# A language-model tower kernel on one core: the output side of the last batch begun inside its own scan, with four accumulator pairs behind it

## The diff under test

The tables of slots become an object, `Behind`, with a density. In the scan of the last batch the output side of the batch before it is packed closer (0.8 slot for each matmul unit where there was 1). In the slots that this leaves at the end of that scan, O of the last batch's own token half 0 is begun for both column halves, up to channel pair 5 (28 matmuls each): column half 0 in `f_ps`, column half 1 in `m_ps` and `x_ps`. Behind the scan, token half 1 is accumulated in `dA_ps` and `hT_ps`; channel pairs 6 and 7 are read from `xcg` in SBUF instead of through DRAM, silu(z) of the last group is read from `z_st`, and turns, scores, W and low-rank products of the two token halves are interleaved by hand. The rows, the turned rows and the statistics have a copy for each token half.

```diff
+BEHIND = Behind((0, 124), 1, (16, 16), (76, 83), (92, 95, 97, 99, 99, 105, 128), (104, 122), (109, 126),
+                ((42, 81), (49, 81)))
+BEHIND_LAST = Behind((0, 106), 0.8, (16, 14), (61, 68), (77, 80, 82, 84, 85, 91, 111), (89, 105), (94, 109),
+                     ((36, 66), (36, 66)))
+EARLY_F, EARLY_MX = 214, 236
+EARLY_SLOT = {}
+for p in range(28):
+    EARLY_SLOT.setdefault(EARLY_F + int(0.8 * p), []).append((0, 0, p // 4 - 1, p % 4))
+    EARLY_SLOT.setdefault(EARLY_MX + int(0.7 * p), []).append((0, 1, p // 4 - 1, p % 4))
...
+        tail_rows_bank = {(0, 0): (f_ps[:, 0, :], f_ps[:, 1, :]), (0, 1): (m_ps[:, :], x_ps[:, :]),
+                          (1, 0): (dA_ps[:, 0, :], dA_ps[:, 1, :]), (1, 1): (hT_ps[:, 0, :], hT_ps[:, 1, :])}
+        tail_turned_bank = (tail_rows_bank[0, 0], tail_rows_bank[1, 1])
+        tail_dense_bank = (tail_rows_bank[0, 0], tail_rows_bank[1, 0])
...
+            def tail():
+
+                tail_pairs(1, 0, range(1, 6))
+                for tp, half in ((0, 0), (0, 1), (1, 0)):
+                    tail_pairs(tp, half, (6, 7))
+                tail_pairs(1, 1, range(-1, 4))
+                tail_turn(0)
+                tail_pairs(1, 1, (4, 5))
+                tail_rank(0)
+                tail_pairs(1, 1, (6, 7))
+                for k in range(4):
+                    tail_dense(0, 0, k)
+                tail_mask_turned(0)
+                tail_low_rank(0, 0)
+                tail_dense(0, 1, 0)
+                tail_turn(1)
+                tail_dense(0, 1, 1)
+                tail_dense(0, 1, 2)
+                tail_rank(1)
+                tail_dense(0, 1, 3)
+                tail_low_rank(0, 1)
+                for k in range(4):
+                    tail_dense(1, 0, k)
+                tail_mask_turned(1)
+                tail_low_rank(1, 0)
+                for k in range(4):
+                    tail_dense(1, 1, k)
+                tail_low_rank(1, 1)
...
             def fill(it, slot):
...
+                if it.last:
+                    for row in EARLY_SLOT.get(slot, ()):
+                        tail_out(*row)
...
             def step(it, s):
                 back = s % 16 == 0 and (it.scan if s else it.scan_before)
                 if back:
                     for half in range(2):
+                        if it.tail:
+                            tail_pairs(1, 0, (half - 1,))
                         y_back(it, s, half)
```

More of the change, by code:

```diff
@@ L30 @@
 SLOTS = 4 * STEPS
[L31 to L38, removed]
@@ L39, with __init__, put, get @@
-RT_SLOT = {4 * (h + 24) + 3: tp for tp, h in HALVES}
-LR_SLOT = {4 * (h + 26) + 18 * half: (tp, half) for tp, h in HALVES for half in range(2)}
+class Behind:
+    def __init__(self, starts, dense, o_gap, norm, scores, low_rank, added, stats):
+        self.at = {}
+        for tp, h in enumerate(starts):
+            for p in range(72):
+                half, kp, m = p // 36, p % 36 // 4 - 1, p % 4
+                self.put("O", h + int(dense * (p + 2 * half)), (tp, half, kp, m))
+            for p in range(32):
+                half, k, m = p // 16, p % 16 // 4, p % 4
+                self.put("W", h + low_rank[half] - o_gap[half] + int(dense * (p % 16)), (tp, half, k, m))
+            for half in range(2):
+                self.put("A_O", h + int(dense * (35 + 38 * half)) + 5, (tp, half))
+                self.put("V_S", h + stats[tp][half], (tp, half))
+                self.put("LR", h + low_rank[half], (tp, half))
+                self.put("V_ADD", h + added[half], (tp, half))
+            for j in range(4):
+                self.put("T", h + norm[0] + j, (tp, j))
+                self.put("A_T", h + norm[0] + j + 6, (tp, j))
+            for m in range(8):
+                self.put("FL", h + norm[0] + 4 + m, (tp, m))
+            for kind, slot in zip(("V_M", "A_RS", "P_RS"), (norm[1], norm[1] + 3, norm[1] + 7)):
+                self.put(kind, h + slot, tp)
+            for kind, slot in zip(("A_FL", "V_SC", "A_EXP", "V_CH", "RT", "A_XM", "A_OUT"), scores):
+                self.put(kind, h + slot, tp)
+    def put(self, kind, slot, what):
+        self.at.setdefault((kind, slot), []).append(what)
+    def get(self, kind, slot):
+        return self.at.get((kind, slot), ())
+    def slots(self, kind):
+        return sorted((slot, what) for (k, slot), rows in self.at.items() if k == kind for what in rows)
@@ L42, with tail_count @@
+TAIL = ([("O", tp, half, kp) for tp, half in ((0, 0), (0, 1), (1, 0)) for kp in range(6)]
+        + [("O", tp, half, kp) for tp, half in ((0, 0), (0, 1), (1, 0)) for kp in (6, 7)]
+        + [("O", 1, 1, kp) for kp in range(8)]
+        + [("W", tp, half, k) for tp in range(2) for half in range(2) for k in range(4)])
+TAIL_Y = [at for at, row in enumerate(TAIL) if row[0] == "O" and row[3] < 6]
+def tail_count(kind, at):
+    return sum(row[0] == kind for row in TAIL[:at + 1])
 E1_SLOT, E2_SLOT, E3_SLOT = 6, (10, 13, 16, 19), 28
@@ L56 @@
 GATHER_AT = 40
[L58 to L64, removed]
 A_ZS = {7: 0, 24: 1, 71: 2, 82: 3, 100: 4, 111: 5, 225: 6, 235: 7}
@@ L69 @@
 A_SP = {slot + 5: gi for slot, gi in D_SLOT.items()}
[L71 to L75, removed]
 V_CONV = A_TAP
@@ L145, in __init__ @@
         self.scan = 0 <= b < nb
-        self.behind = 1 <= b <= nb
+        self.behind = 1 <= b < nb
+        self.last = b == nb - 1
+        self.tail = b == nb
+        self.side = BEHIND_LAST if self.last else BEHIND
         self.ahead = b < nb - 1
@@ L153, in z_tiles @@
         own = {slot: (self.b, tile) for slot, tile in Z_SLOT.items() if tile >= 4} if self.scan else {}
+        if self.last:
+            own = {slot: (self.b, tile) for slot, tile in Z_LAST.items()}
         if self.b == 0:
@@ L169, in fills @@
         if self.behind:
-            rows += [(slot, "m", ("T", b - 1, tp)) for slot, tp in RT_SLOT.items()]
-            rows += [(slot, "x", ("FL", b - 1, tp)) for slot, (tp, m) in FL_SLOT.items() if m == 0]
+            rows += [(slot, "m", ("T", b - 1, tp)) for slot, tp in self.side.slots("RT")]
+            rows += [(slot, "x", ("FL", b - 1, tp)) for slot, (tp, m) in self.side.slots("FL") if m == 0]
+        if self.last:
+            rows += [(EARLY_MX, bank, ("O", b)) for bank in "mx"]
         rows += [(slot, "mx"[z_in_x(tile)], ("Z", bz, tile)) for slot, (bz, tile) in self.z_tiles().items()]
@@ L469, in step @@
                 for slot in range(4 * s, 4 * s + 4):
[L470 to L482, removed]
+                    if it.behind:
+                        for tp, half, kp, m in it.side.get("O", slot):
+                            if m == 0 and kp >= 0:
+                                load_w(bb, 24 * tp + 8 * half + kp, w_o[8 * half + kp])
+                                load_y(bb, tp, half, kp)
+                            elif m == 0 and half == 0:
+                                load_low(bb, tp)
+                        for tp, half, k, m in it.side.get("W", slot):
+                            if m == 0:
+                                load_w(bb, 24 * tp + 16 + 4 * half + k, w_f[4 * half + k])
+                    if it.last:
+                        for tp, half, kp, m in EARLY_SLOT.get(slot, ()):
+                            if m == 0 and kp >= 0:
+                                load_tail(("O", tp, half, kp))
+                            elif m == 0 and half == 0:
+                                load_low(it.b, tp)
                     if it.ahead and slot in X_SLOT:
@@ L511, in step @@
                                   .rearrange("o i p t -> p (o i) t")).then_inc(xcg_loaded, 16)
[L512 to L515, removed]
+                    if not (it.last and g == 3):
+                        ge(sp, yg_done, 4 * G)
+                        sp.nop(nofuse=True)
+                        load_szg(it.b, g, 0)
+                if n == 3 and (it.scan if g else it.scan_before and not it.tail):
                     gp, by = (g - 1) % GROUPS, it.b if g else it.b - 1
@@ L542, in _ @@
             run(step)
+            load_low(NB - 1, 1)
+            for row in TAIL[12:]:
+                load_tail(row)
         @block.gpsimd
@@ L652, in step @@
                 G = GROUPS * it.b + g
-                if it.behind and not it.scan and s < 2:
+                if it.tail and s < 2:
                     add_parts(S)
@@ L666, in step @@
                 for slot in range(4 * s, 4 * s + 4):
-                    if it.behind and slot in P_RS:
-                        second_root(it.b - 1, P_RS[slot])
+                    for tp in it.side.get("P_RS", slot) if it.behind else ():
+                        second_root(it.b - 1, tp)
                     if it.ahead and slot == P_E2:
@@ L696, in _ @@
             run(step)
+            for tp in range(2):
+                second_root(NB - 1, tp)
         @block.tensor
@@ new lines, in tail_pairs, with tail_turn @@
+            def tail_pairs(tp, half, kps):
+                for kp in kps:
+                    for m in range(4):
```

(118 more changed lines are left out.)

197 lines of the change are left out of this document (161 added, 36 removed).

## The computation

```python
h = embed(x)                                   # low-rank token embedding, 8 batches x 512 tokens x 1024
# attention block (a selective state-space scan), on layernorm(h)
x, z = split(layernorm(h) @ in_proj_w)         # 2048 channels each
xc = silu(conv4(x)); dt, Bm, Cm = project(xc)  # 16 states
for t in range(512):                           # per channel and state
    h_t = exp(dt_t * A) * h_t + dt_t * B_t * x_t
    y_t = sum_n h_t[n] * C_t[n]
y = (y + D * xc) * silu(z)
h = h + y @ out_proj_w                         # "O" rows below, kp = 0..7: pairs of 128-channel tiles
# feed-forward block, on layernorm(h)
out = n @ W.T + b                              # "W" rows below
final = low-rank product of n, rank chosen by the highest of 4 gate scores
h = h + out + final
```

## Baseline

| | before |
|---|---|
| median of 3 runs | 4527.73 us (4506.81 to 4531.11) |
| profiled execution | 4522.16 us, span 4520.4 us |
| TensorE matmul busy (PE) | 3796.4 us, 84% |
| VectorE busy (DVE) | 3961.8 us, 88% |
| GpSimd busy (POOL) | 3605.6 us, 80% |
| ScalarE busy (ACT) | 2671.4 us, 59% |
| mean granted TensorE clock | 0.934 of full |

### One profiled run, no edit

The page is one execution under the profiler, slowest core; times in us unless marked ns, Lnnn a source line. Parts: engine busy times, 40 slices in busy tenths (PEclk is TensorE's granted clock), DMA queues, the critical chain, the costliest instruction groups (busy, mean ns, idle before and its releaser), DMA issues.

```text
span 4520.4 us, 53121 instructions
## 1 busy us (share of the span) xinstructions
PE 3796.4 (84%) x15905; PEld 2165.2 (48%) x15905; DVE 3961.8 (88%) x4728; ACT 2671.4 (59%) x4006; POOL 3605.6 (80%) x3084
## 2 busy tenths in 40 slices
PE   7777668898898888888898988888888987978798
PEld 4444445454444544454454544444444544444444
DVE  2788999999999999999999999999999999989910
ACT  2466656666567666666666665666666665665500
POOL 0577889888898889888898888978888888989800
PEclk9788869999999999999999999999999999999999
DMA  5344335464454545454454545555454544544454
GB/s 176 106 143 141 94 104 169 139 192 147 160 182 160 159 152 170 149 181 150 153 189 148 172 141 181 162 168 161 141 171 144 189 146 150 185 144 152 137 164 148
DMA packets 368176, 702.75 MB, mean 155 GB/s; under 512 B 32289, under 2 KB 138929, under 8 KB 367762
## 3 DMA queue, kind: packets, MB, share of 16 engines
q1 hardware_dynamic: 226160, 434.79, 29.5%
q10 hardware_dynamic: 140194, 260.37, 18.0%
q0 software_dynamic: 1536, 4.20, 0.3%
HBM read 573.13 MB, written 126.10 MB: 155 GB/s over the span
## 4 chain that ended last, share of the span: by engine, by line
DVE 27%; PE 26%; POOL 21%; issue 19%; ACT 5%; DMA 1%; ACTq 0%; DVEq 0%; POOLq 0%; SPq 0%
POOL dBx L664 14%; DVE h_sb L1293 12%; DVE y_acc L1113 8%; PE f_ps L831 7%; PE hT_ps L780 6%; POOL y_acc L584 4%; PE f_ps L867 3%; PE m_ps L932 3%; PE f_ps L760 2%; ACT dA_ps L1642 2%; POOL y_acc L603 2%; ACT y_part L1453 1%; DVE xcg L1124 1%; PE x_ps L957 1%; DVE dt_sb L1131 1%
## 5 line engine op out<-in xcount | busy, mean ns | idle before, releaser
L664 POOL TENSOR_TENSOR dBx<-u_sb,b_row 128x512 f32<-128x512 f32 x2048 | 2562.9, 1274 | 338.0 <-DVE h_sb L1293 335.8
L1293 DVE TENSOR_TENSOR_SCAN h_sb<-dA_ps,dBx 128x512 f32<-128x512 f32 x2048 | 2458.8, 1212 | 153.5 <-ACT dA_ps L1642 81.4
L1642 ACT ACTIVATE dA_ps<-dt_sb,a_sb 128x512 f32<-128x512 f32 x2048 | 1405.2, 689 | 813.8 <-DVE h_sb L1293 785.7
L780 PE MATMUL hT_ps<-ident,h_sb 128*128 128x128 f32 x8192 | 1333.7, 290 | 459.5 <-DVE y_acc L1113 373.6
L780 PEld LDWEIGHTS hT_ps<-ident,h_sb 128*128 128x128 f32 x8192 | 1009.9, 149 | 1467.6 <-DVE y_acc L1113 564.6
L831 PE MATMUL f_ps<-w_ring,y_ring 128*128 128x512 f32 x2048 | 1048.2, 604 | 0.0
L1113 DVE SCALAR_TENSOR_TENSOR y_acc<-hT_ps,c_now,y_acc 128x512 f32<-128x512 f32 x1368 | 993.7, 726 | 52.4 <-PE hT_ps L780 48.7
L584 POOL TENSOR_TENSOR y_acc<-y_acc,y_part 128x512 f32<-128x512 f32 x448 | 571.5, 1276 | 197.3 <-ACT y_part L1453 197.3
L867 PE MATMUL f_ps<-w_ring,h2nT 128*128 128x512 f32 x1024 | 541.8, 621 | 26.7 <-DVE res L1165 26.7
L1453 ACT ACTIVATE y_part<-hT_ps,c_now 128x512 f32<-128x512 f32 x448 | 306.8, 685 | 237.3 <-PE hT_ps L780 235.3
L932 PE MATMUL m_ps<-lowT,m_ring 128*128 128x512 f32 x736 | 388.4, 654 | 47.0 <-DVE cz L1179 32.7
(11 more groups left out here) (173 smaller groups left out, 3064.0 us busy)
## 6 DMA issues: line engine op xcount, KB each, us to landing
b_row<-b_rows ACTq DMA_DIRECT2D x512, 256.0 KB, 3.6
w_ring<-w_o SPq DMA_DIRECT2D x256, 512.0 KB, 3.9
y_ring<-y_spill SPq DMA_DIRECT2D x256, 256.0 KB, 4.6
w_ring<-w_f SPq DMA_DIRECT2D x128, 512.0 KB, 4.1
m_ring<-m_in SPq DMA_DIRECT2D x256, 128.0 KB, 4.3
u_sb<-xc_spill SPq DMA_DIRECT2D x32, 1024.0 KB, 8.1
xcg<-xc_spill SPq DMA_DIRECT2D x32, 1024.0 KB, 8.1
silu_z_spill<-z_st ACTq DMA_DIRECT2D x64, 512.0 KB, 3.0
```

The lines of the kernel that those rows point to most:

```text
L664: nc.gpsimd.tensor_tensor(dBx[:, (4 * S + i) % NX, :], u_sb[:, g % 2, i, :], b_row[:, s % 4, :], ALU.mult) \
L780: mm = nc.tensor.transpose(hT_ps[:, tb % 2, i * P:(i + 1) * P], h_sb[:, (4 * S + i) % NH, tb * P:(tb + 1) * P], ident[:, :])
L1293: nc.vector.tensor_tensor_scan(h_sb[:, (4 * S + i) % NH, :], dA_ps[:, i % 2, :], dBx[:, (4 * S + i) % NX, :], 0.0, ALU.mult, ALU.add).then ...
L1642: nc.scalar.activation(dA_ps[:, i % 2, :], dt_sb[:, g % 2, i, :], ACT.Exp, scale=a_sb[:, 4 * g + i, n:n + 1]).then_inc(exp_done, 1)
```

## Forecast, written ahead of the run

TensorE was taken to bound the stretch behind the last scan and VectorE the scan itself. Behind the scan 57 us less (48.6 moved, about 9 hidden, about 1 back), 12 us lost in it: 45 us less, 4482 us, range 4462 to 4508.

## On the chip

The edit saved 0.83% of the run time.

| | before | after |
|---|---|---|
| median | 4520.02 us (20 runs) | 4483.25 us (20 runs) |
| spread | 4506.61 to 4532.88 us | 4465.6 to 4504.38 us |
| profiled span | 4520.4 us | 4482.4 us |
| ratio | | 0.9917, 95% interval 0.9903 to 0.9931 |

The kernel became 0.8% faster, 37 us. In a second set of runs of both kernels it was 32 us: the ratio was 0.9936 (0.9912 to 0.996).

A forecast was written before the change was run, and what follows sets the result against it.

The forecast's parts named there:

- The stretch behind the scan is bound by TensorE, and 48.6 us of matmuls leave it: Behind the last scan, TensorE sets the time; moving 56 O matmuls out saves 7.4 + 41.2 = 48.6 us.
- Hidden waits are worth 9 us less 1 us for the mask: Behind the scan, four accumulator pairs hide TensorE's waits for copies and adds, about 9 us; the mask's copy costs about 1.
- The scan gives 12 us back: In the last scan, VectorE waits for transposes, 5 to 10 us, plus a few from closer packing: 12 us lost.
- net forecast of 45 us less: Whole kernel: 57 us gained behind the scan less 12 us lost in the last scan, 45 us less.
- VectorE waited for TensorE's transposes only 8.4 us in the last scan of before: Inside the last scan, VectorE sets the time, since it waited for TensorE's transposes only 8.4 us.
- The loss comes in the last 83 us, because the early matmuls fill TensorE there: Last 83 us of the scan: early O brings TensorE near 80 us busy; VectorE waits, losing 5 to 10 us.
- A few more microseconds are lost to the closer packing: In the last scan before its last 83 us, closer packing costs a few us, within the 12 us in all.
- The way to a slower kernel, each slot of the whole last scan 16% longer: TensorE limits the whole last scan of some 510 us: 80 us lost, about 4550 us; slower by over 0.5%: 0.02.

The follow-up runs named there:

- half early: Changed kernel with only 16 of 28 O matmuls of each column half early, the other 24 behind the scan: median 4501.3 us, ratio 0.9971 to before.

## Afterwards

### Why the prediction was nearly right, and where it missed

**The measured outcome and its cause.** The kernel went from 4520.0 to 4483.3 us (ratio 0.9917). The main cause: 56 output matmuls left the stretch behind the last scan, where hardly anything runs beside TensorE. That stretch fell from 214.8 to 155.8 us. In a kernel with the new order of the work behind the scan, but with the last scan left as it was and the 56 matmuls behind it, the stretch took 203.9 us. So 48.1 us come from the moved matmuls and 10.9 us from the order. About 22 us were given back in the last scan, which took 477.6 us in that kernel and 499.8 us with the whole change. What took them is mainly the closer packing of the output side of batch 7 of 8, which made room for the matmuls, and not the matmuls themselves. 59.0 - 22.2 = 36.8 us, close to the difference of the medians, 36.8 us in the first set of runs and 32 us in the second.

**The stretch behind the scan is bound by TensorE, and 48.6 us of matmuls leave it.** Right. Moving them back behind the scan (with the packing kept) brought the stretch from 155.8 to 203.9 us, 48.1 us or 0.859 us for each matmul.

**Hidden waits are worth 9 us less 1 us for the mask.** Right: the waits of TensorE went from 10.0 to 1.9 us, the mask's 1.4 us included. The new order as a whole was worth 10.9 us; the other 2.8 us are busy time of TensorE (199.0 us before, 196.0 us with the new order alone), part of it work that now starts before the stretch does. The prediction has no term for these.

**The scan gives 12 us back.** Right in direction, too small: 22.2 us against the kernel with the new order alone, 14.2 us against the single trace of before, in which one copy on VectorE was 3.65 us longer by chance. This is the term that was mis-sized. The net forecast of 45 us less stood 8 us above the measured 37. That the forecast time of 4482 us was nearer than that is luck: the three first runs of before, from which it was counted, had a median 8 us above that of 20.

**VectorE waited for TensorE's transposes only 8.4 us in the last scan of before.** This reading took one row of several. All its waits for TensorE there came to some 14 us, and its longest item was another, 18.3 us of waits for the exponentials of ScalarE. Two of the other rows of the kernel before (who waited for whom, total us, times, longest):

```profile
DVE h_sb L1293 <- ACT dA_ps L1642: 18.3, 14, 2.5
DVE h_sb L1293 <- PE hT_ps L780: 4.4, 7, 1.4
```

With the whole change the waits for ScalarE came to 25.6 us, against 18.1 us with the new order alone; the prediction has no term for them.

**The loss comes in the last 83 us, because the early matmuls fill TensorE there.** This step failed, though its numbers came out near. In the last 84 us TensorE was busy 76.0 us with the whole change (80 of 83 were forecast) and VectorE 72.5 us, where it was 78.6 us with the new order alone. But with the packing and nothing early VectorE was busy only 74.9 us there, with TensorE busy 53.9 us at a granted clock of 0.57. So the 48.1 us of matmuls cost 2.4 of the 6.1 us. Over the last 16 steps they raised TensorE's busy time from 88.8 to 114.0 us, by 25.2 us only, since the granted clock rose from 0.65 to 0.94 and the transposes of these steps took 39.6 us instead of 57.6. The group of the last 16 steps took 121.4 us with nothing early, 123.7 with 32 matmuls early and 124.5 with all 56. Over the whole scan the packed kernel with nothing early took 504.6 us, no less than the 499.8 us with everything early; some 4 us of the 504.6 are slow small instructions of that one trace. By the medians the early matmuls gained the kernel 38.7 us in one pair of kernels and 49.0 us in another, of the 48.1 us that left the stretch behind the scan; that puts their cost in the scan at 9 us in the one and nothing in the other, with a scatter of about as much.

**A few more microseconds are lost to the closer packing.** This was nearly all of the cost. Packing the output side of the batch before to 0.8 of its length, with the table of the z products that goes with it, brought the scan from 477.6 to 504.6 us, and to 501.3 us where three z products were also moved a little. The third of the four groups of 16 steps grew from 117.9 to 128.0 us, mostly since VectorE's statistics, scores and adds moved into it (106.8 to 116.1 us busy) out of the fourth (109.8 to 103.7 us). The fourth group gave nothing back: at its start low-rank, z and W products stand so close that in the changed kernel TensorE was busy 37.4 us of 42 at a granted clock of 0.84, and VectorE fell from 41.7 to 33.4 us busy. Taking the worst meeting of two products apart returned 1.3 us with the early matmuls and nothing without them. That the sum of TensorE's work binds there is read from these rows and was not tried.

**The way to a slower kernel, each slot of the whole last scan 16% longer.** It did not come: the first two groups of the changed kernel took 249.4 us, 244.2 us with the new order alone. The scan itself is 485.6 us long in the trace of before, and not some 510 us.

### What to carry to other kernels

At the end of a program, where one engine runs alone, work of that engine that can be done earlier is gained there in full (48.1 us here). The price is paid by whatever must be pushed closer together to make room, and here that was more than the moved work itself cost where it went. When an engine shows slack at a lowered clock, don't add up its busy time as if it were work: added work may raise the clock and cost little. Cut the stretch by stages and compare the idle time of the engine that sets the pace, stage by stage, before and after. Where a cost of a few microseconds is read from one trace against another, look first for single instructions that were slow in only one of them.

### What the runs showed of the hardware that was not expected

One small instruction goes with much of the scatter between executions. Once in each batch VectorE copies 128x64 elements (`c_now`). In the eight traces (64 copies) it took 0.67 to 1.35 us 50 times, 3.77 to 3.80 us 12 times and 4.48 to 4.49 us twice. In one trace of the changed kernel, a long and a short copy, then GpSimd's instructions around the two:

```profile
2788.57 3.78 DVE L1566 COPY c_now<-bcn 128x64 f32<-128x64 f32 x1
...
3314.24 1.32 DVE L1566 COPY c_now<-bcn 128x64 f32<-128x64 f32 x1
```
```profile
2787.36 2.50 POOL L786 TENSOR_TENSOR xcg<-xcg,szg 128x512 f32<-128x512 f32 x2
2789.83 2.47 POOL L766 TENSOR_TENSOR dBx<-u_sb,b_row 128x512 f32<-128x512 f32 x2
...
3313.01 2.50 POOL L786 TENSOR_TENSOR xcg<-xcg,szg 128x512 f32<-128x512 f32 x2
```

The long copy ended at 2792.35 us, when GpSimd's second pair ended (2792.30 us), and the short one at 3315.56 us, when the pair beside it ended (3315.51 us). The multiply of 128x8 elements that took 5.63 us in the packed kernel ended in the same way, at 4181.19 us, with a GpSimd instruction that ended at 4181.16 us. A full batch in the middle of the kernel that starts with the long copy (3.8 us) takes some 525.6 us, one with a copy of 1.3 us 518.8 us; the copy itself is 2.5 us of these 6.8. The Trainium skill (SBUF — State Buffer, "Who interferes with whom") names an exclusive lock on ports that VectorE and GpSimd share, taken by copies in some modes; the ends of these copies agree with that, but no run here took GpSimd's work away to show it. For the comparison it matters that the last scan of before in its trace had a copy of 4.48 us, as had that of the kernel with half early (4.49 us), and the changed kernel one of 0.81 us.
